# Two wide attention sites of a fused decoder: softmax division ahead of the transposes, value products with features on the partitions

## The chip, the cores and the metric

One Trainium2 chip, 8 cores, each running the same program on its own eighth of the batch (16 of 128 sequences of 64 tokens, 1024 tokens a core); no core talks to another. The time is the device time of the slowest core, in microseconds; the table below has it for three runs of the kernel before.

## The reference

Four decoder blocks in a row, all in f32, D = 128, 16 heads, 64 tokens a sequence:

```python
x = _L0_xattn_ref(x, ctx, ...)           # self, cross, FFN 128; heads of 8
x = _L1_xattn_ref(x, ctx, mask, mask...) # self, cross, FFN 512; heads of 64: the wide one
x = _L2_xattn_ref(x, ctx, ...)           # rotary self, cross, FFN 512; heads of 8
x = _L3_xattn_ref(x, ctx, ...)           # self, cross, mixture of 8 experts, top 2
```

Block 1 is the one that the change touches. Its attention, once causal over itself and once over the context:

```python
H, DK, DV = 16, 64, 64
scores = jnp.einsum('bhqd,bhkd->bhqk', q, k)          # q, k, v: x @ w + b, width 1024
if causal: scores = jnp.where(causal_mask, NEG_INF, scores)
scores = jnp.where(padding_mask[:, None, None, :], scores, NEG_INF)
attn = jax.nn.softmax(scores / math.sqrt(DK), axis=-1)
attn = jnp.nan_to_num(attn, nan=0.0, posinf=0.0, neginf=0.0)
out = jnp.einsum('bhqk,bhkd->bhqd', attn, v)
out = out.transpose(0, 2, 1, 3).reshape(Bq, Sq, H * DV)
return out @ wo + bo
```

## The kernel before, in words

A core's 1024 tokens are 8 units of 128 tokens (two sequences each), or 4 streams of two units. There are 8 attention sites, numbered 0 to 7, two a block; sites 2 and 3 are the wide ones (heads of 64), the others have heads of 8. One list of steps, `ORDER`, written by a planner, names every piece of work as `kind:site.unit` or `kind:site.stream`. Each engine walks the same list and does its own share of every step in that order, so the list sets the order of work within each engine, and semaphores order the engines among each other. TensorE (PE) writes to 4 banks of `work` (a ring: the k-th job takes bank k mod 4 and waits until its last reader is done) and to 4 banks of `sc` for scores. `warm:n` makes PE run n matmuls of no use, to keep it busy.

For a wide unit the steps are: `qk` (per stream; L742: 8 pairs of projections of 256 columns; ACT adds the query bias on L1060, VectorE (DVE) the key bias on L1266), `v` (L764: 8 matmuls of 64 tokens by 512 columns a stream; DVE adds the bias on L1325), `scores` (L788 masks, L799 products), `shift` (DVE: row maximum L1350, subtraction L1354, from `sc` into `probs`), `exp` (ACT, in place, L1105), `turn` (PE transposes `probs`, L849; ACT copies to `pT`, L1114), `sums` (DVE, L1359: row sums of `probs` after `exp`), `pv` (L866: for each of 8 head pairs 4 products of 64x64x64; the queries come out on the partitions), `scale` (DVE: reciprocal L1366, factor for rows without a key L1367, and two products out of PSUM into `att`, L1374), `out_turn` (PE transposes `att`, 8 of 128x128, L896; ACT copies to `attT`, L1130), `residual` (L910: 8 accumulating matmuls with the output weights) and `add` (DVE: L1399 and the statistics L1217, L1218). POOL does the layer norms (L1617, L1618, L1645, L1683, L1684).

`probs`, `pT` and `att` have two buffers, by unit's parity; `attT` has one. A f32 matmul appears in the trace as two records, a transpose as one. SyncE issues the weight loads in parts: part 1 is layer 1's, 4608 KB.

## Time and profile before

| | |
|---|---|
| median of 3 runs | 596.63 us (596.48 to 596.79) |
| the profiled execution | 600.15 us, span of its slowest core 598.3 us |
| spans of the cores | 594.5, 598.3, 588.6, 592.6, 579.3, 580.1, 579.4, 579.7 us |
| granted clock of the cores | 0.983 to 0.994 |
| busy share of the span | PE 92%, DVE 77%, ACT 53%, POOL 42% |
| HBM | 17.20 MB read, 3.83 MB written |

The profile is of core 1, the slowest. Its times are microseconds unless marked ns. PE is TensorE's matmuls, PEld its weight loads, L12 a line of the kernel. "Busy" counts the time in which at least one instruction of the engine runs; PE's records overlap each other, so that the mean duration of a record is longer than the distance between two. The chain is followed back from the last instruction, at each step to what released it or to the instruction before it on its engine.

### The profile page before, as it was taken

The numbers are of one execution on the slowest core, as the hardware profiler recorded it, in microseconds if no ns is written. First come the engines' busy times: TensorE is split into PE (matmuls) and PEld (weight loads), VectorE is DVE, ScalarE is ACT, GpSimd is POOL, SyncE is SP. The second block draws the span as 40 slices with busy tenths as digits, with TensorE's granted clock in tenths as the row PEclk, the third lists the DMA queues.
The fourth block names the chain that finished last, engine by engine and source line by source line (L and its number), as shares of the span: only waits on it lengthen the run. The fifth ranks groups of instructions, "written<-read, shape, count | busy, mean of one in ns | idle before, by whom it ended". The sixth has DMA issues, their size and how long they took to land.

```text
span 598.3 us, 18618 instructions; the slowest of 8 cores (579.3 to 598.3 us)
## 1 busy us (share of the span) xinstructions
PE 547.8 (92%) x7498; PEld 440.4 (74%) x7498; DVE 458.4 (77%) x1057; ACT 314.8 (53%) x638; POOL 249.1 (42%) x356
## 2 busy tenths in 40 slices
PE   3989889999999999998998999999999898679896
PEld 2666677787878779787786677777777776568896
DVE  3798999878987787887857989977799999414443
ACT  2475576465444345343444365678978653245352
POOL 2144557323300332021589857547454542701441
PEclk9999999999999999999999999999999989879899
DMA  8997000000000000000000700000000000110213
GB/s 179 290 293 62 1 3 2 1 2 3 2 2 2 3 2 1 3 3 1 2 1 2 283 2 3 2 1 2 3 3 3 2 2 1 51 41 15 62 47 101
DMA packets 14066, 22.21 MB, mean 37 GB/s; under 512 B 2472, under 2 KB 12208, under 8 KB 13344
## 3 DMA queue, kind: packets, MB, share of 16 engines
q1 hardware_dynamic: 12992, 19.00, 12.2%
q0 software_dynamic: 992, 2.05, 1.0%
q8 instruction: 61, 1.00, 0.7%
q14 instruction: 21, 0.17, 0.1%
HBM read 17.20 MB, written 3.83 MB: 35 GB/s over the span
## 4 chain that ended last, share of the span: by engine, by line
PE 57%; DVE 21%; ACT 6%; issue 6%; another core or an unknown queue 3%; POOL 3%; DMA 2%; SPq 1%; DVEq 0%; POOLq 0%; ACTq 0%
PE work L742 9%; PE work L849 6%; PE work L910 6%; DVE top L1350 5%; PE work L764 5%; DVE probs L1354 3%; PE work L866 3%; PE work L751 3%; PE sc L799 3%; PE work L880 3%; PE sc L981 3%; PE work L896 2%; PE work L990 2%; PE sc L827 2%
## 5 line engine op out<-in xcount | busy, mean ns | idle before, releaser
L1617 POOL TENSOR_SCALAR rstd<-stat 128x2 f32<-128x2 f32 x52 | 11.9, 229 | 212.4 <-DVE stat L1218 211.8
L1114 ACT ACTIVATE pT<-work 128x512 f32<-128x512 f32 x128 | 69.0, 596 | 43.9 <-PE work L849 43.7
L1350 DVE TENSOR_REDUCE top<-sc 128x16 f32<-128x1024 f32 x64 | 77.8, 1215 | 8.3 <-PE sc L827 6.0
L1105 ACT ACTIVATE probs<-probs 128x1024 f32<-128x1024 f32 x64 | 67.4, 1056 | 25.2 <-DVE probs L1354 24.9
L1354 DVE TENSOR_TENSOR probs<-sc,top 128x1024 f32<-128x1024 f32 x64 | 78.4, 1224 | 2.5
L1645 POOL TENSOR_SCALAR normed_more<-raw,stat,rstd 128x128 f32<-128x128 f32 x88 | 70.1, 805 | 2.9
L849 PE MATMUL work<-const,probs 128*128 128x128 f32 x512 | 68.0, 276 | 3.3 <-DVE att L1387 1.1
L849 PEld LDWEIGHTS work<-const,probs 128*128 128x128 f32 x512 | 56.5, 141 | 13.2 <-issue 7.2
L880 PEld LDWEIGHTS work<-v,pT 128*64 128x64 f32 x1536 | 48.7, 138 | 8.7 <-issue 6.8
L880 PE MATMUL work<-v,pT 128*64 128x18 f32 x1536 | 52.5, 212 | 1.2 <-ACT pT L1114 0.9
L1130 ACT ACTIVATE attT<-work 128x512 f32<-128x512 f32 (+1 forms) x64 | 26.1, 435 | 45.2 <-PE work L896 38.8
L910 PE MATMUL work<-w_sb,attT 128*128 128x128 f32 x320 | 46.3, 283 | 3.4 <-ACT attT L1130 1.3
L742 PE MATMUL work<-hT,w_sb 128*128 128x256 f32 x192 | 47.5, 380 | 0.0
L1266 DVE TENSOR_SCALAR keys<-work,col 128x256 f32<-128x256 f32 x64 | 30.8, 483 | 19.5 <-PE work L742 19.3
L910 PEld LDWEIGHTS work<-w_sb,attT 128*128 128x128 f32 x320 | 39.7, 191 | 7.2 <-issue 4.3
L1060 ACT ACTIVATE keys<-work,col 128x256 f32<-128x256 f32 x64 | 30.4, 475 | 26.8 <-PE work L742 26.5
L1712 POOL TENSOR_TENSOR keys<-kT,const 128x512 f32<-128x512 f32 x24 | 25.0, 1040 | 37.3 <-ACT kT L1070 28.3
L1618 POOL TENSOR_TENSOR rstd<-rstd,const 128x2 f32<-128x2 f32 x52 | 37.7, 725 | 4.3
L742 PEld LDWEIGHTS work<-hT,w_sb 128*128 128x128 f32 x192 | 35.7, 190 | 4.8 <-DVE keys L1266 0.2
L1049 ACT ACTIVATE hT<-work,col 128x256 f32<-128x256 f32 x44 | 24.6, 562 | 25.0 <-PE work L680 25.0
L1663 POOL DMA_INDIRECT expert_out<-c_tok,c_normed_more x19 | 18.2, 957 | 46.1 <-DVE c_tok L1578 44.2
L751 PE MATMUL work<-hT,w_sb 128*128 128x256 f32 x96 | 30.1, 425 | 6.3 <-DMA w_sb<-weights 5.3
(187 smaller groups left out, 1131.1 us busy)
## 6 DMA issues: line engine op xcount, KB each, us to landing
w_sb<-weights SPq DMA_DIRECT2D x1, 4608.0 KB, 22.1
w_sb<-weights SPq DMA_DIRECT2D x2, 2048.0 KB, 10.7
row<-rows SPq DMA_DIRECT2D x1, 1344.0 KB, 11.4
w_sb<-weights SPq DMA_DIRECT2D x1, 1280.0 KB, 23.0
slot_rows<-hid_late SPq DMA_DIRECT2D x1, 1235.0 KB, 34.3
c_normed_more<-slot_rows SPq DMA_DIRECT2D x19, 65.0 KB, 2.0
w_sb<-weights SPq DMA_DIRECT2D x1, 516.0 KB, 24.7
res<-x SPq DMA_DIRECT2D x4, 128.0 KB, 8.5
```

The source lines that it names most:

```text
L742: nc.tensor.matmul(bank[:, 0:SW], W(f"w{name}{a}", c * P, P), src[:, cols], start=True, stop=True).then_inc(ring.filled(job), 1)
L751: nc.tensor.matmul(bank[:, 0:SW], W(f"w{name}{a}"), src[:, s * SW:(s + 1) * SW], start=True, stop=True).then_inc(ring.filled(job), 1)
L849: i = nc.tensor.transpose(bank[:, c * P:(c + 1) * P], probs[:, u % 2, hp * P:(hp + 1) * P], ident)
L880: i = nc.tensor.matmul(bank[b * T:(b + 1) * T, hp * w:(hp + 1) * w], pT[:, u % 2, hp, b * T:(b + 1) * T], v8[:, (2 * (u % 4) + b) * HP + h ...
L910: i = nc.tensor.matmul(bank[:, 0:D], attT[:, c, :], W(f"wo{a}", c * D, D), start=c == 0, stop=c == chunks - 1)
L1105: nc.scalar.activation(probs[:, u % 2, :], probs[:, u % 2, :], ACT.Exp, scale=float(dk) ** -0.5).then_inc(exp_done, 1)
L1114: nc.scalar.activation(pT[:, u % 2, 4 * half:4 * half + 4, :], bank, ACT.Copy)\
L1266: nc.vector.tensor_scalar(kW[:, c, :], bank[:, 0:SW], COL(f"bk{a}", c), None, ALU.add)\
L1350: link(nc.vector.tensor_reduce(top[:, u % 2, :].rearrange("p (g j) -> p g j", g=RG), S4, X_AXIS, ALU.max))
L1354: nc.vector.tensor_tensor(probs4, S4, top4, ALU.subtract).then_inc(scores_read, 1)
L1618: nc.gpsimd.tensor_tensor(rstd[:, units], rstd[:, units], K("minus_half"), ALU.pow)\
L1645: i = nc.gpsimd.tensor_scalar(normed[:, u, :], src[:, u, :], stat[:, u, 0:1], rstd[:, u:u + 1], ALU.subtract, ALU.mult)
```

## The change

In the two wide sites the softmax division moves. A new step `weigh` on DVE sums the rows of `probs`, takes the reciprocal, multiplies in the factor for rows without a key, and multiplies all 1024 columns of `probs` in place. `turn` on PE waits for it. `pv` exchanges its operands, so that features come out on the partitions and queries on the columns: the result is already the transpose that the output projection wants. `out_turn` and `scale` are gone for these sites; a step `att` on ACT copies the two `pv` banks to `attT`. As the two sequences of a unit hold the two heads of a pair in opposite partition halves, `residual` runs once for each sequence (64 stationary columns), the second with a copy `wx` of the output weights whose halves are exchanged. That copy adds 2 x 1024 columns (2 x 512 KB) to layer 1's weights. `att` shrinks to 128 columns, and two small buffers of the routing, `own_expert` and `some_bias`, move into columns of `attT` that are free by then.

The list of steps is derived anew, for the whole kernel: 1102 steps before, 1085 after; the warm matmuls in it are 200 before and 193 after.

```diff
 ORDER = """
...
+ffn_up:0.1 turn:1.5 norm_turn:2.0 warm:8 qk:2.0 ffn_down:0.2 scale:1.5 ffn_down:0.3 pv:1.5 add:1.4 add:1.5
+exp:1.6 ctx_turn:3.0 norm:1.1 shift:2.0 exp:1.7 res:1.1 scores:2.0 fetch:4 norm:2.0 scale:1.6 shift:2.1
+ctx_rstd:0 turn:1.6 warm:1 pv:1.6 turn:1.7 rstd:2.1 v:2.0 weigh:2.0 exp:2.0 norm_turn:2.1 norm_turn:1.2
+exp:2.1 warm:6 ffn_up:0.2 rstd:1.2 qk:2.1 ffn_down:0.4 ffn_down:0.5 scale:1.7 turn:2.0 weigh:2.1 norm:1.2
+norm:2.1 add:1.6 add:1.7 pv:1.7 att:2.0 ctx_turn:3.3 shift:2.2 pv:2.0 add:2.0 scores:2.1 turn:2.1 ctx_turn:3.2
+residual:2.0 shift:2.3 exp:2.2 att:2.1 pv:2.1 res:1.2 norm_turn:1.3 v:2.1 weigh:2.2 norm_turn:2.2 ffn_up:0.3
...
+            if SITES[a]["wide"]:
+                put(f"wx{a}", w)
...
-        att = sb("att", [P, 2, H * DKB])
+        att = sb("att", [P, 2, D])
         attT = sb("attT", [P, HP, P])
+        attW = attT[:].rearrange("p c t -> p (c t)").rearrange("p (b c t) -> p b c t", b=2, t=T)
...
-                        pe.wait_ge(exp_done, NU * a + u + 1)
+                        if SITES[a]["wide"]:
+                            pe.wait_ge(weighed, WEIGH_N[(a, u)])
+                        else:
+                            pe.wait_ge(exp_done, NU * a + u + 1)
...
                                 for j in range(2):
-                                    keys = slice(j * T, (j + 1) * T)
                                     for b in range(2):
-                                        i = nc.tensor.matmul(banks[j][b * T:(b + 1) * T, hp * DKB:(hp + 1) * DKB],
+                                        keys, to = slice(j * T, (j + 1) * T), (j + b) % 2 * T
+                                        i = nc.tensor.matmul(banks[b][to:to + T, hp * T:(hp + 1) * T],
+                                                             vW[keys, 2 * (u % 2) + b, hp, :],
                                                              pT[keys, u % 2, hp, b * T:(b + 1) * T],
-                                                             vW[keys, 2 * (u % 2) + b, hp, :],
                                                              start=True, stop=True)
...
-                        chunks = HP if SITES[a]["wide"] else 1
-                        for c in range(chunks):
-                            if c % 4 == 0:
-                                ring.wait_read(pe, ("out_turn", a, u, c // 4))
-                            i = nc.tensor.matmul(bank[:, 0:D], attT[:, c, :],
-                                                 W(f"wo{a}", c * D, D), start=c == 0, stop=c == chunks - 1)
+                        if SITES[a]["wide"]:
+                            for b in range(2):
+                                ring.wait_read(pe, ("pv", a, u, b))
+                            for c in range(HP):
+                                for b, w in enumerate(("wo", "wx")):
+                                    i = nc.tensor.matmul(bank[b * T:(b + 1) * T, 0:D], attW[:, b, c, :],
+                                                         W(f"{w}{a}", c * D, D), start=c == 0, stop=c == HP - 1,
+                                                         skip_group_check=True)
...
+                        if kind == "att":
+                            for b in range(2):
+                                job = ("pv", a, u, b)
+                                bank = ring.wait_filled(act, job)
+                                nc.scalar.activation(attW[:, b, :, :], bank, ACT.Copy).then_inc(ring.read(job), 1)
...
-                    elif kind == "sums":
+                    elif kind == "weigh":
                         a, u = step[1:]
+                        den_u = den[:, u % 2, :]
+                        some_key = valid[:, int(SITES[a]["causal"]), u:u + 1]
 
                         dve.wait_ge(exp_done, NU * a + u + 1)
-                        link(nc.vector.tensor_reduce(den[:, u % 2, :], heads(probs[:, u % 2, :]), X_AXIS, ALU.add))
+                        link(nc.vector.tensor_reduce(den_u, heads(probs[:, u % 2, :]), X_AXIS, ALU.add))
+                        link(nc.vector.reciprocal(den_u, den_u))
+                        link(nc.vector.tensor_scalar(den_u, den_u, some_key, None, ALU.mult))
+                        nc.vector.tensor_tensor(heads(probs[:, u % 2, :]), heads(probs[:, u % 2, :]), over_keys(den_u),
+                                                ALU.mult).then_inc(weighed, 1)
...
-                            for half in range(2):
-                                job = ("pv", a, u, half)
-                                bank = ring.wait_filled(dve, job)
-                                r8 = den_u[:, half::2].rearrange("p (h o) -> p h o", o=1)
-                                nc.vector.tensor_tensor(
-                                    att[:, u % 2, 512 * half:512 * half + 512].rearrange("p (h d) -> p h d", d=DKB),
-                                    bank.rearrange("p (h d) -> p h d", d=DKB), r8.to_broadcast([P, 8, DKB]),
-                                    ALU.mult).then_inc(ring.read(job), 1)
```

## Rows read from the trace of the kernel before

**Rows 1.** The page's busy time by engine (busy us, share, instructions)

```profile
PE 547.8 (92%) x7498; PEld 440.4 (74%) x7498; DVE 458.4 (77%) x1057; ACT 314.8 (53%) x638; POOL 249.1 (42%) x356
```

**Rows 2.** Busy time by stage: window, length, each engine, granted clock, DMA, GB/s

```profile
0.00:102.00 102.00, 84.59 (x1202) 61.26 (x1203) 82.18 (x182) 55.28 (x109) 44.20 (x65) 1.00 0.51 122
102.00:305.00 203.00, 199.71 (x3148) 160.41 (x3147) 165.46 (x317) 92.84 (x171) 53.69 (x85) 1.00 0.01 2
340.00:500.00 160.00, 149.13 (x2232) 119.88 (x2232) 140.78 (x336) 110.72 (x210) 86.44 (x127) 0.99 0.01 3
500.00:598.30 98.30, 81.67 (x582) 73.01 (x582) 43.71 (x159) 40.41 (x118) 33.28 (x35) 0.91 0.17 48
```

**Rows 3.** Chain that ended last, by line, window 102 to 305 us

```profile
by line: PE work L742 27.3%; PE work L910 14.2%; PE work L764 14.2%; PE work L866 8.8%; PE work L849 8.4%; PE sc L799 8.4%; PE work L896 6.6%; PE sc L788 3.5%; PE work L927 1.8%; PE work L680 1.6%; issue 1.5%; PE work L880 1.5%; PE work L91
```

**Rows 4.** Pieces of that chain: start us, us, engine, line, records

```profile
183.32 6.91 PE work L742 x32
190.23 1.09 PE work L866 x64
191.32 1.98 PE work L910 x16
193.30 0.87 PE work L896 x8
...
199.00 1.79 PE work L910 x16
...
202.53 2.02 PE sc L799 x128
...
224.87 1.02 PE work L896 x8
```

**Rows 5.** Waits of DVE, window 102 to 305 us: total, times, longest

```profile
DVE keys L1266 <- PE work L742: 19.3, 52, 0.4
```

**Rows 6.** Timeline of PE and its weight loads: start us, us, instructions

```profile
194.59 0.14 PEld L764 LDWEIGHTS work<-w_sb,hT 128*64 128x64 f32 x2 [0.29 <-issue]
195.02 0.14 PEld L764 LDWEIGHTS work<-w_sb,hT 128*64 128x64 f32 x2 [0.28 <-issue]
...
450.05 0.69 PE L772 MATMUL work<-w_sb,hT 128*64 128x64 f32 x16
450.56 0.64 PE L772 MATMUL work<-w_sb,cT 128*64 128x64 f32 x16
```

**Rows 7.** Group of the warm matmuls, whole run (busy us, mean ns | idle before)

```profile
L707 PE MATMUL work<-quad_rows 128*128 128x256 bf16 x200 | 28.5, 286 | 1.2 <-DVE logits L1461 0.6 <-DVE scaled L1387 0.6
```

**Rows 8.** Groups by line and form, DVE, whole run (busy us, mean ns)

```profile
L1354 DVE TENSOR_TENSOR probs<-sc,top 128x1024 f32<-128x1024 f32 x64 | 78.4, 1224 | 2.5
L1350 DVE TENSOR_REDUCE top<-sc 128x16 f32<-128x1024 f32 x64 | 77.8, 1215 | 8.3 <-PE sc L827 6.0 <-PE sc L799 1.4
L1374 DVE TENSOR_TENSOR att<-work,den 128x512 f32<-128x512 f32 x32 | 20.6, 686 | 3.6 <-PE work L866 3.0 <-DVE den L1367 0.2
L1359 DVE TENSOR_REDUCE den<-probs 128x16 f32<-128x1024 f32 x16 | 19.4, 1211 | 0.6 <-ACT probs L1105 0.3
L1399 DVE TENSOR_TENSOR raw<-work,res 128x128 f32<-128x128 f32 x48 | 13.8, 288 | 11.7 <-PE work L910 11.0
L1367 DVE TENSOR_SCALAR den<-den,valid 128x16 f32<-128x16 f32 x16 | 3.9, 243 | 0.6
L1563 DVE COPY vW<-w_sb 128x512 f32 x19 | 8.1, 428 | 15.2 <-PE sc L981 6.2 <-issue 5.5 <-remote 3.5
L1454 DVE TENSOR_SCALAR c_normed_more<-c_tok,stat,rstd 128x128 f32<-128x128 f32 x8 | 3.5, 496 | 0.1
```

**Rows 9.** Groups by line and form, ACT, whole run (busy us, mean ns)

```profile
L1105 ACT ACTIVATE probs<-probs 128x1024 f32<-128x1024 f32 x64 | 67.4, 1056 | 25.2 <-DVE probs L1354 24.9
L1130 ACT ACTIVATE attT<-work 128x512 f32<-128x512 f32 x32 | 17.4, 595 | 38.8 <-PE work L896 38.8
```

**Rows 10.** DMA issues, layer 1's weights (size, us to landing)

```profile
w_sb<-weights SPq DMA_DIRECT2D x1, 4608.0 KB, 22.1
```

More of the change, by code:

```diff
@@ new lines @@
+norm:2.1 add:1.6 add:1.7 pv:1.7 att:2.0 ctx_turn:3.3 shift:2.2 pv:2.0 add:2.0 scores:2.1 turn:2.1 ctx_turn:3.2
+residual:2.0 shift:2.3 exp:2.2 att:2.1 pv:2.1 res:1.2 norm_turn:1.3 v:2.1 weigh:2.2 norm_turn:2.2 ffn_up:0.3
+add:2.1 exp:2.3 residual:2.1 rstd:2.2 qk:2.2 weights:3 res:2.0 weigh:2.3 scores:2.2 res:2.1 ffn_down:0.6
+rstd:1.3 norm:1.3 turn:2.2 ffn_down:0.7 fetch:5 turn:2.3 norm:2.2 pv:2.2 shift:2.4 shift:2.5 att:2.2 rstd:3.0
+pv:2.3 att:2.3 add:2.2 residual:2.2 res:1.3 exp:2.4 v:2.2 weigh:2.4 norm_turn:3.0 exp:2.5 rstd:2.3
@@ new lines @@
+norm_turn:2.3 add:2.3 norm:3.0 residual:2.3 qk:2.3 weigh:2.5 scores:2.3 turn:2.4 shift:2.6 norm_turn:3.1
+qk:3.0 exp:2.6 shift:2.7 weigh:2.6 ctx_stats:1 turn:2.5 norm:2.3 add:2.4 pv:2.4 att:2.4 res:2.3 pv:2.5
+residual:2.4 exp:2.7 att:2.5 v:2.3 weigh:2.7 residual:2.5 add:2.5 res:2.2 shift:3.0 turn:2.6 scores:3.0
+att:2.6 weights:2 pv:2.6 qk:3.1 turn:2.7 rstd:3.1 norm:3.1 exp:3.0 residual:2.6 norm_turn:3.2 shift:3.1
+rstd:3.2 norm:3.2 weigh:3.0 scores:3.1 add:2.6 fetch:6 rstd:3.3 res:3.0 weigh:3.1 exp:3.1 pv:2.7 norm:3.3
@@ new lines @@
+att:2.7 res:3.1 turn:3.0 qk:3.2 residual:2.7 shift:3.2 res:3.2 exp:3.2 add:2.7 v:3.0 turn:3.1 pv:3.0 rstd:4.0
+norm:4.0 shift:3.3 fetch:7 rstd:4.1 pv:3.1 att:3.0 norm_turn:3.3 weigh:3.2 add:3.0 weigh:3.3 att:3.1
+residual:3.0 ctx_rstd:2 scores:3.2 exp:3.3 v:3.1 turn:3.2 shift:3.4 turn:3.3 qk:3.3 pv:3.2 res:4.0 shift:3.5
+weigh:3.4 residual:3.1 exp:3.4 scores:3.3 exp:3.5 add:3.1 att:3.2 weigh:3.5 pv:3.3 add:3.2 residual:3.2
+norm:4.1 v:3.2 res:4.1 residual:3.3 att:3.3 add:3.3 shift:3.6 norm_turn:4.0 turn:3.4 res:3.3 turn:3.5 att:3.4
@@ new lines @@
+ffn_down:1.5 ctx_norm:0 res:5.1 k:4.0 q:4.0 stats:6.2 rstd:6.1 stats:6.3 v:4.0 ffn_up:1.3 scores:4.0
+ctx_norm:1 ctx_norm:2 norm:6.1 rstd:5.2 res:4.3 warm:3 norm_turn:6.1 exp:4.0 norm:5.2 shift:4.0 warm:5 q:4.1
+k:4.1 res:5.2 shift:4.1 ffn_down:1.6 ffn_down:1.7 res:6.0 turn:4.0 exp:4.1 v:4.1 rstd:5.3 rstd:6.2 norm:6.2
+norm:5.3 stats:6.4 stats:6.5 scores:4.1 turn:4.1 exp:4.2 shift:4.2 pv:4.0 warm:8 out_turn:4.0 scale:4.0
+res:5.3 norm_turn:6.2 turn:4.2 weights:5 shift:4.3 k:4.2 q:4.2 residual:4.0 pv:4.1 stats:6.6 scale:4.1 pv:4.2
@@ new lines @@
+exp:6.6 exp:6.7 v:6.3 scores:7.0 res:10.0 turn:6.6 turn:6.7 shift:7.0 add:6.4 residual:6.4 exp:7.0
+out_turn:6.5 v:7.0 scale:6.6 pv:6.6 load:1 norm_turn:10.1 rstd:10.1 residual:6.5 turn:7.0 load:2 out_turn:6.6
+pv:6.7 norm:10.1 add:6.5 rstd:10.2 q:7.1 residual:6.6 shift:7.1 add:6.6 exp:7.1 pv:7.0 scores:7.1 scale:6.7
+norm_turn:10.2 weights:4 res:9.3 scale:7.0 shift:7.2 ctx_turn:7.3 out_turn:6.7 norm:10.2 k:7.2 q:7.2 turn:7.1
+shift:7.3 res:10.1 store:0 add:6.7 out_turn:7.0 exp:7.2 residual:6.7 v:7.1 rstd:10.3 pv:7.1 exp:7.3 scale:7.1
@@ L602, in decoder_stack @@
         OUT_N = {x: n + 1 for n, x in enumerate([s[1:] for s in steps if s[0] == "out_turn"])}
+        WEIGH_N = {x: n + 1 for n, x in enumerate([s[1:] for s in steps if s[0] == "weigh"])}
         def wait_pv(engine, a, u):
@@ L611, in wait_att @@
         def wait_att(engine, a, u):
-            sites = [k for k in range(8) if SITES[k]["out"]]
+            sites = [k for k in range(8) if SITES[k]["out"] and not SITES[k]["wide"]]
             n = NU * sites.index(a) + u - 2
             pa, pu = sites[n // NU], n % NU
-            ring.wait_filled(engine, ("out_turn", pa, pu, 1 if SITES[pa]["wide"] else 0))
+            ring.wait_filled(engine, ("out_turn", pa, pu))
         def token_major(tokens):
```

249 lines of the change are left out of this document (100 added, 149 removed).

## The prediction

> **What bounds the kernel now.** I read the page's head first, then the busy time by stage, then, for the stage the change touches, the chain of work that ended last, the waits, and last the durations by form. The page says PE 92% and DVE 77% [rows 1]; both are averages over unlike stages. By stage [rows 2] the reader is to see that the wide stage (layer 1, sites 2 and 3, about 102 to 305 us, 203 us long) is different from the rest: PE is busy 199.7 of 203.0 us (98.4%), DVE 165.5 (81.5%), ACT 92.8, POOL 53.7. In the narrow stage of 340 to 500 us PE has 93.2% and DVE 88.0%, so there both limit. The chain within the wide stage [rows 3] is TensorE nearly throughout, and "issue" is 1.5% of it. That PE is full and not merely overlapped is seen in the pieces of the chain: 32 records of the 256-column projections take 6.91 us, 216 ns each, and the next piece starts where they end [rows 4], at a granted clock of 1.00, its level of 2.4 GHz [rows 2].
>
> The Trainium skill, Perfetto Trace Analysis, Identifying the Most-Contended Engine, says that matmul busy share is no good measure and that the share of LDWEIGHTS should be used; by that this stage is 160.4 of 203.0 us, 79%, and DVE with 81.5% would be the more contended engine. The even pitch of the chain's pieces speaks for PE here; the rule's outcome is what the first rival below works out from rows.
>
> DVE's idle time matters as the second limit. Of its 37.5 idle us in the stage, 19.3 are short waits for the projection matmuls (52 of them, at most 0.4 us) [rows 5]: DVE empties every other bank of a step "qk" at PE's pace and can do nothing else in its fixed order. So DVE is held for about 165.5 + 19.3 = 184.8 of 203 us, 91%.
>
> **The change, part by part.** There are 16 wide units (8 in each of sites 2 and 3).
>
> *The attention output's transposes go.* Each unit issued 8 of them on PE; in the chain 8 take 0.87 us, and 1.02 us where they follow a tiled step (64-column or 64-row tiles) [rows 4]. The excess belongs to leaving the tiled step and will fall on whatever follows instead. Removed: 16 x 0.87 = 13.9 us, all in a stage whose end PE sets. Upper bound 16 x 1.02 = 16.3.
>
> *The output projection is halved in width.* 8 full matmuls (16 records, 1.79 us a unit) become 16 of 64 stationary columns, 128 moving ones: 32 records. No row has that size. Around it: the narrow value projection (64 moving columns) starts its next 16 records 0.51 us later, 32 ns a record; the wide one (512) loads weights for two records every 0.43 us, 215 ns a record [rows 6]. The straight line between them gives 58 ns at 128 columns, so 32 x 58 = 1.86 us, 0.07 more; 16 units: +1.1. Bounds: 32 x 54 = 1.72 (half of the 108 ns that a 128-column record has at the 216 for 256), a gain of 1.1 in all, and 32 x 112 = 3.58 if the two column halves did not overlap, +28.6. The rows lie close to the first, since both neighbours do overlap.
>
> *Tiled steps.* After a tiled step the next full step is longer: projection 1.98 after a value product against 1.79, transposes 1.02 against 0.87 [rows 4], so 0.15 to 0.19 us each time. Counted through both lists from "qk:2.0" to "residual:3.7", changes from tiled to full go from 26 to 29, all changes of form from 57 to 66. I take +0.5 us (3 x 0.17); bounds 0 and 9 x 0.17 = 1.5.
>
> The Trainium skill, TensorEngine Tiling (Array Packing), Key Properties, says that changing the tiling mode drains the engine, and it speaks against this change, which makes one more step tiled. The trace agrees with such a cost, at 0.15 to 0.19 us; were each of the 16 projections to cost a switch, it would be +2.7 us in place of +0.5.
>
> *The value products.* 32 matmuls of 64x64x64 as before (64 records, 1.09 us), operands exchanged, and the four array quadrants now visited so that neighbours share a column half. No row has this order; the score products, in the old order, take 2.02 for 128 records [rows 4], 1.01 for 64. I take 0, the shapes being equal; bounds: 1.01 (a gain of 1.3 in all), and on the other side two-way in place of four-way overlap, 64 x 32 ns (the narrow value projection's pace, two-way and of 64 columns too [rows 6]) = 2.05, +0.96 a unit, +15.4.
>
> *Warm matmuls.* The new list has 7 between "scores:2.0" and "scores:3.0", where the old one has none; 28.5 us for 200 of them [rows 7] is 0.14 each: +1.0. They stand where the list's author expects PE to wait, so bounds 0 and 1.0.
>
> PE's sum: -13.9 + 1.1 + 0.5 + 1.0 = -11.3 us; for the whole stage 199.7 - 11.3 = 188.4 busy.
>
> *DVE.* Per unit the two scalings out of PSUM go, 2 x 0.686 = 1.37 us; the row sum 1.21, reciprocal and factor (0.24 each) stay but move ahead of the transposes; a product over 1024 columns in SBUF comes. By form it is the score shift, 1.224 [rows 8]; bounds: 1024 columns at the copy's pace of 512 in 0.428, 0.86, and 1.22 times 496/288 (the slowest form of 128 columns against the usual one [rows 8]), 2.1. So DVE has -0.15 a unit, -2.4 in all (from -8 to +12), 163.1 left. It is in cover as long as PE is behind; it is the thing that comes next.
>
> *The moved wait.* "turn" on PE now waits for "weigh" instead of "exp". Behind it on PE stand all later steps. One unit's wait lengthens by 1.21 + 0.24 + 0.24 + 1.22 = 2.9 us, while behind the value product the 1.37 and the transposes' 0.87 go. The buffer of probabilities is held for shift 1.215 + 1.224 [rows 8], exp 1.06 [rows 9], weigh 2.9, transposes 0.9: 7.3 us, and comes round every two units, some 25 us; no limit. On ACT two copies of a unit out of PSUM (0.595 each) replace two copies (0.595 each) [rows 9]: 0; ACT is 46% busy. The SBUF of the routing masks moves, with no new wait: 0. The weight load of layer 1 grows by two matrices of 512 KB; 4608 KB land 22.1 us after issue [rows 10], so about +4.9 us; the core moves 122 GB/s in the first 102 us and 2 after it [rows 2], so the loads are over well before the stage: 0 (it would show if PE waited for part 1).
>
> *What is late next.* With PE at its present 98.4% the stage would take 188.4/0.984 = 191.5 us, 11.5 less. But then DVE would be at 163.1/191.5 = 85%, and held for 182.4 us, 95%. A line between the two stages of [rows 2] (DVE 81.5%, PE 98.4%; DVE 88.0%, PE 93.2%) gives for a stage of S us a DVE share of 163.1/S and a PE share of 98.4 - 0.8 x (DVE share - 81.5); 188.4/S meets it at S = 194.9 (DVE 83.7, PE 96.6). Gain 8.1 us. I choose this over the full 11.5 because DVE's held time is so near.
>
> *The list outside the stage.* Every stage is reordered: 1102 steps against 1085, warm matmuls 200 against 193. PE idles 17.4 of the first 102 us, 10.9 in 340 to 500, and 16.6 after 500 [rows 2]; a new order may win or lose some of that. I take 0, with 5 us either way.
>
> **Sum.** Against the profiled execution: 600.15 (span 598.3 and 1.85 around it) - 8.1 = 592.05. The median of the runs shown is 596.63, 3.5 below the profiled one, so 596.63 - 8.1 = 588.5 us.
>
> **The rivals.** (1) DVE takes over. If every DVE wait but those for the value product (3.0 [rows 8]) stays, as its fixed order suggests, the stage is 203 - 2.4 - 3.0 = 197.6 long: -5.4, 591.2 us. For it: held 91% today. Against: part of DVE's waits are waits for a PE that is behind, and shrink with it. (2) PE stays full and the new list also saves idle time elsewhere: -11.5 and up to 7 more, 578 to 585. (3) The new list costs elsewhere what the stage gains, for instance in the narrow stages where DVE and PE both limit: 596 to 600. (4) Slower: the new quadrant order in the value products halves their overlap. Place: PE in each wide "pv"; price +15.4 against -11.3, so +4.1, 600.7 us. It decides from 1.09 + 11.3/16 = 1.80 us a unit on. For it: no row shows the order. Against: equal shapes, and two separate banks as before.
>
> **How the numbers follow.** Forecast 0.56 at 588.5 (own range 584.5 to 592.5); rival 1 0.17; rival 2 0.11; rival 3 0.10, half of it within 0.2%; rival 4 0.06. The range of 578 to 596 leaves out rival 4, two thirds of 3 and the end of 2, some 0.17. Faster by over 0.2% (below 595.4; 0.2% is about what a measurement can tell from no change): 0.56 + 0.17 + 0.11 = 0.84; within it 0.05; slower 0.11.
>
> **What would show it.** In the profile after: no transposes of "att"; projection 32 records in about 1.9 us (3.6 would be the missing overlap); value product 1.1 us for 64 records (2.05 is rival 4); "weigh" product near 1.22; the stage near 195 us, with DVE held more than PE idles. PE idle above 5% in it would be rival 1. I am wrong if the stage keeps 203 us, or if the time moves outside it by more than 5 us.

## The result, and the profile after

The changed kernel takes 614.14 us (median of 5 runs, 605.62 to 643.74), the kernel before 596.79 beside it (596.48 to 600.66). The ratio is 1.023, 95% interval 1.0171 to 1.0288: slower, where a gain was forecast (588.5, range 578 to 596).

In some runs a pair of cores (0 and 1, 2 and 3, and so on) works at a granted clock well under the others', so from here on an "undisturbed" core or run is one without such a pair (mean clock under 0.96), and steps are compared on undisturbed cores only.

The page of the kernel after, of its slowest core; answers to [rows 1] and [rows 10]:

```profile
PE 545.0 (89%) x7619; PEld 430.0 (70%) x7619; DVE 453.0 (74%) x1041; ACT 319.2 (52%) x640; POOL 252.1 (41%) x356
...
q8 instruction: 62, 1.02, 0.7%
...
PE 55%; DVE 21%; issue 10%; ACT 5%; DMA 3%; POOL 3%; another core or an unknown queue 2%; DVEq 0%; SPq 0%; ACTq 0%; POOLq 0%
...
L754 PE MATMUL work<-hT,w_sb 128*128 128x256 f32 x96 | 29.5, 431 | 10.1 <-DMA w_sb<-weights 9.1
...
w_sb<-weights SPq DMA_DIRECT2D x1, 5632.0 KB, 24.8
```

PE is less busy than before by 2.8 us and yet the span is 13.8 us longer (612.1 against 598.3). The two pages are of cores with different mean clocks, 0.964 (core 7) and 0.983; core 1 after, at 0.985, has PE busy for 532.6 us. "DMA 3%" in the chain and the 9.1 us that L754, the narrow projections, waited for weights are the first thing to see; 2.3 of the 9.1 are a wait at 6.5 us of a kind that the kernel before has too, 6.7 are new, at 344 us. Cores and clocks of that run:

```profile
core 1: 584.3 us, clock 0.985
core 2: 603.9 us, clock 0.936
core 3: 609.7 us, clock 0.937
core 4: 593.8 us, clock 0.983
```

The stages, kernel after, core 1 (window, length, PE, PEld, DVE, ACT, POOL busy, clock, DMA, GB/s). The first is the wide stage, from its first projection to its last output projection; it answers to the second of [rows 2]:

```profile
98.60:298.80 200.20, 191.59 (x3296) 146.69 (x3294) 163.09 (x299) 92.87 (x171) 55.51 (x83) 1.00 0.01 2
...
320.00:340.00 20.00, 12.31 (x131) 9.18 (x129) 11.29 (x24) 7.09 (x14) 11.34 (x18) 0.77 0.62 211
340.00:360.00 20.00, 19.09 (x290) 14.75 (x288) 18.06 (x42) 9.11 (x19) 12.96 (x19) 0.98 0.01 2
```

The same stretches of the kernel before, core 4:

```profile
100.20:301.90 201.70, 200.14 (x3155) 161.19 (x3154) 165.07 (x317) 93.10 (x171) 54.44 (x86) 1.00 0.01 2
...
320.00:340.00 20.00, 18.89 (x245) 13.94 (x244) 18.76 (x44) 8.94 (x16) 17.95 (x26) 1.00 0.61 211
```

Over the eight cores before, the wide stage is 201.7 to 204.1 us, mean 203.2. After, cores 0, 1 and 4 take 200.2 to 200.5. PE's work in it fell by 8.6 us (200.14 to 191.59), the stage by 3. And at 320 us, behind the stage, PE loses 6.6 us and clock. On cores 2 and 3 the stage took 218.5 and 221.5 us. What holds core 1 behind 320 us is one row of the chain and one of PE's timeline:

```profile
320.54 15.50 DMA w_sb<-weights
336.08 3.78 PE L754 MATMUL work<-hT,w_sb 128*128 128x256 f32 x8 [6.60 <-DMA w_sb<-weights]
```

The new list has step `weights:5` (on PE: wait for part 5 of the weights) ahead of `shift:4.3 k:4.2`; the old one had it some 145 steps later, behind `out_turn:5.3`. The DMA itself did not move (about 62% DMA share at 320 to 340 us in both). PE's wait at this step is 4.0 to 6.7 us on the eight cores.

### The profile page after: what moved, and what is told of

It reads as the page before. It is cut to its first block, busy times and chain, and to the rows that moved or that the text cites. A ratio compares the mean times of both kernels' runs of the same rounds, so it can differ in the third digit from the quotient of the medians.

```text
span 612.1 us, 18808 instructions; the slowest of 8 cores (584.3 to 612.1 us)
## 1 busy us (share of the span) xinstructions
PE 545.0 (89%) x7619; PEld 430.0 (70%) x7619; DVE 453.0 (74%) x1041; ACT 319.2 (52%) x640; POOL 252.1 (41%) x356
## 3 DMA queue, kind: packets, MB, share of 16 engines
q8 instruction: 62, 1.02, 0.7%
## 4 chain that ended last, share of the span: by engine, by line
PE 55%; DVE 21%; issue 10%; ACT 5%; DMA 3%; POOL 3%; another core or an unknown queue 2%; DVEq 0%; SPq 0%; ACTq 0%; POOLq 0%
PE work L745 8%; PE work L855 5%; PE work L904 5%; DVE top L1350 4%; PE work L886 4%; PE work L754 4%; PE work L767 3%; DMA w_sb<-weights 3%; PE work L988 3%; PE sc L830 2%; PE work L872 2%; PE work L997 2%; PE sc L979 2%; PE sc L802 2%
## 5 line engine op out<-in xcount | busy, mean ns | idle before, releaser
L855 PE MATMUL work<-const,probs 128*128 128x128 f32 x512 | 69.6, 282 | 4.3 <-ACT hid_late L1157 1.3
L1634 POOL TENSOR_SCALAR normed_more<-raw,stat,rstd 128x128 f32<-128x128 f32 x88 | 71.9, 826 | 2.5
L855 PEld LDWEIGHTS work<-const,probs 128*128 128x128 f32 x512 | 58.0, 144 | 17.8 <-issue 9.0
L886 PEld LDWEIGHTS work<-v,pT 128*64 128x64 f32 x1536 | 50.2, 141 | 9.8 <-issue 7.6
L754 PE MATMUL work<-hT,w_sb 128*128 128x256 f32 x96 | 29.5, 431 | 10.1 <-DMA w_sb<-weights 9.1
L1652 POOL DMA_INDIRECT expert_out<-c_tok,c_normed_more x19 | 18.2, 957 | 47.9 <-DVE c_tok L1567 45.2
L1019 ACT ACTIVATE keys<-kT,const 128x256 f32<-128x256 f32 x48 | 21.9, 503 | 24.2 <-POOL kT L1694 23.7
L1168 ACT ACTIVATE hid_late<-sc,tile_bias 128x128 f32<-128x128 f32 x76 | 21.1, 380 | 24.2 <-remote 6.7
L904 PE MATMUL work<-w_sb,attT 128*64 128x128 f32 x512 | 33.2, 283 | 0.5 <-ACT attT L1128 0.5
## 6 DMA issues: line engine op xcount, KB each, us to landing
row<-rows SPq DMA_DIRECT2D x1, 1344.0 KB, 11.3
```

What stands on the lines that cost most here:

```text
L754: nc.tensor.matmul(bank[:, 0:SW], W(f"w{name}{a}"), src[:, s * SW:(s + 1) * SW], start=True, stop=True).then_inc(ring.filled(job), 1)
L855: i = nc.tensor.transpose(bank[:, c * P:(c + 1) * P], probs[:, u % 2, hp * P:(hp + 1) * P], ident)
L886: i = nc.tensor.matmul(bank[b * T:(b + 1) * T, hp * w:(hp + 1) * w], pT[:, u % 2, hp, b * T:(b + 1) * T], v8[:, (2 * (u % 4) + b) * HP + h ...
L904: i = nc.tensor.matmul(bank[b * T:(b + 1) * T, 0:D], attW[:, b, c, :], W(f"{w}{a}", c * D, D), start=c == 0, stop=c == HP - 1, skip_group_ ...
L1634: i = nc.gpsimd.tensor_scalar(normed[:, u, :], src[:, u, :], stat[:, u, 0:1], rstd[:, u:u + 1], ALU.subtract, ALU.mult)
```

## The experiments

Six sets of runs, each beside the kernel before on the same chip. Medians of undisturbed runs, in brackets how many; "w5_late" is the changed kernel with `weights:5` moved back, and the base of the rest. None of the 6 runs of turns_back (608.9 to 641.0 us) was undisturbed, so it is read by its undisturbed cores alone.

| set | before | kernels |
|---|---|---|
| 1 | 598.2 (17) | changed, again 607.6 (5); w5_late 599.1 (7) |
| 2 | 597.7 (9) | zero_data 594.9 (5); no_product 594.4 (2); whole_residual 595.5 (1) |
| 3 | 599.8 (1) | before_w5_early 609.3 (4); before_swapped 598.9 (5); w5_swapped 596.8 (2); w5_straight 601.0 (2) |
| 4 | 598.6 (6) | w5_shifted 599.5 (1); w5_halves 597.2 (2) |
| 5 | 597.6 (10) | w5_place88 594.8 (2); w5_place21 601.2 (3) |
| 6 | 599.2 (8) | place88_twin 590.8 (5); place88_zero 596.0 (5) |

**The moved wait, undone and put into the kernel before.**

The changed kernel once more, and w5_late:

> The changed kernel once more, unaltered, to see how often and on which cores the granted clock of 0.81 comes in the wide stage. Theory A (the change's own denser TensorE work brings it): at least two of five runs have a core whose mean clock is under 0.95, and the median stays over 605 us, while the kernel before, on the same chip, has none. Theory B (it is a state of the chip that comes to any kernel): the kernel before shows such cores too, or this kernel shows none and its runs lie near 600 us. Both expect the PE wait of 6.6 us at the step weights:5 on every core.

```diff
 ORDER (after)
-norm_turn:6.2 turn:4.2 weights:5 shift:4.3 k:4.2
+norm_turn:6.2 turn:4.2 shift:4.3 k:4.2
-norm_turn:10.2 weights:4
+norm_turn:10.2 weights:4 weights:5
```

> The changed kernel with one step of the list moved: weights:5 (PE's wait for the second half of the experts' weights) from the first units of site 4 to directly behind weights:4, where the weights have long landed. Nothing else differs. Theory 1 (the early wait costs what the chain shows): the 6.6 to 7 us wait of PE at L754 and the clock of 0.58 to 0.85 that follows it are gone, 7 to 10 us less than the unaltered kernel in runs with alike clocks; router, first matmul, on an undisturbed core at 481 us in place of 488. Theory 2 (the wait is hidden by the layer norms of POOL that are late there anyway): under 2 us.

Measured: the changed kernel again 608.27, ratio 1.0166 (1.0078 to 1.0253); w5_late 602.09, ratio 1.0025 (0.9966 to 1.0083). On undisturbed runs 607.6 against 599.1, so the one step costs 8.5 us. (The repeat has the wait at 4.0 to 7.3 us on its cores.) w5_late, core 1:

```profile
99.60:300.20 200.60, 191.33 (x3295) 146.48 (x3294) 163.02 (x299) 92.87 (x171) 55.43 (x83) 1.00 0.01 2
...
320.00:340.00 20.00, 18.48 (x275) 14.43 (x274) 18.58 (x40) 10.28 (x20) 18.10 (x27) 1.00 0.62 212
```

The clock is back at 1.00, PE's 18.5 of 20 us as before. The wide stage didn't change, as it shouldn't.

```diff
 ORDER (before)
-shift:4.3 out_turn:4.0 warm:5 k:4.2
+shift:4.3 out_turn:4.0 warm:5 weights:5 k:4.2
-out_turn:5.3 weights:5 pv:5.4
+out_turn:5.3 pv:5.4
```

> The kernel before with one edit: step weights:5 moved from behind out_turn:5.3 to ahead of k:4.2, where the changed kernel has it. If the wait for part 5 of the weights is what the moved step costs: PE waits 5 to 7 us for the DMA in site 4 on every core, the granted clock of the 40 us behind it falls under 1.00, and the time rises by 5 to 9 us, to 603 to 607. If site 4's other waits hide it: within 1 us of before.

Measured: median 611.46, ratio 1.0057 (0.9986 to 1.0127), because in this set 10 of the 11 runs of the kernel before had a pair at a low clock. Undisturbed it is 609.3 (4 runs) against 599.8 (a single run), 9.5 us more and a little over the 5 to 9 forecast; the spans of undisturbed cores of all runs agree, in the median 603.8 against 594.2 us on cores 0 to 3 and 590.8 against 579.5 on cores 4 to 7. Core 1 shows the wait, which is 5.8 to 9.6 us over the cores:

```profile
341.41 3.78 PE L751 MATMUL work<-hT,w_sb 128*128 128x256 f32 x8 [7.95 <-DMA w_sb<-weights]
```

So the moved wait costs 8.5 to 9.5 us, shown by taking it out of one kernel and putting it into the other. On most cores that is more than the wait itself; the granted clock of 320 to 340 us falls with it, to 0.77 on core 1 of the changed kernel, but no run separates the two. This is nearly the whole loss of undisturbed runs (607.6 - 598.2 = 9.4). Where 8.1 us of gain were forecast, w5_late has none by its slowest cores (599.1 against 598.2) and little by the spans of all undisturbed cores: 576.7 against 579.7 us on cores 0 to 3, 592.2 against 593.4 on cores 4 to 7.

**Code and list apart.** A mechanical rewriting of each list for the other code (`sums`/`scale` become `weigh`/`att`, or back). For the old code with the new list it moves wide steps past each other and what these compute isn't the reference's; only its time is read.

> The engine code of the changed kernel with the old list: sums dropped and weigh put directly behind exp, att in the place of scale, wide residual moved ahead of the next pv where that stood first, some add steps moved back behind their residual. weights:5 is late again. If the code gives what the prediction's TensorE sum says (11 us less work) and the list was the loss: 588 us, at most 597. If DVE takes over with any list: 592 to 600, with PE idle over 5% in the wide stage. If the new matmul forms bring the lower clock, cores under 0.95 appear here and some runs lie over 605 us.

> The engine code of the kernel before with the new list: weigh written back as sums, att as scale, and an out_turn directly ahead of each wide residual; three scale steps, three add steps and one out_turn stand a few places from where that rule would put them, since it would otherwise lock up. It keeps the early weights:5. If the list carries the loss, this one is slower than the kernel before by the 6.6 us wait and more, 603 to 612 us, with the wide stage 12 us longer than the changed kernel's for the 128 transposes. If the lower clock comes from the list, cores under 0.95 appear here; if from the new matmul forms, none.

Measured: 659.03 (ratio 1.1017, 1.0952 to 1.1082) and 677.06 (1.1291). Both expectations missed by over 60 us: PE now waits for DVE, in the first kernel 12.0 us ahead of the value projections and 11.1 ahead of the transposes of `probs`, between 100 and 330 us of core 5. Nothing follows on either part, except that code and list can't be priced apart here.

**Is PE or DVE the bound of the wide stage?**

```diff
 (turns_back; wide residual, behind the waits for the value product)
+for c in range(8):
+    nc.tensor.transpose(bank[:, c % 4 * P:(c % 4 + 1) * P], W(f"wo{a}", c * P, P), ident)
 (no_product; "weigh": the product for heads 0 and 1 alone)
-nc.vector.tensor_tensor(heads(probs[:, u % 2, :]), heads(probs[:, u % 2, :]), over_keys(den_u), ...
+nc.vector.tensor_tensor(heads(probs[:, u % 2, :])[:, 0:2, :], ..., over_keys(den_u)[:, 0:2, :], ...
```

> w5_late with eight 128x128 transposes put back ahead of each of the 16 wide residuals, into the residual's own bank, which the residual then overwrites (before had as many there, L896, 0.87 us a unit). Theory 'PE bounds the wide stage, and its gain was lost to something else': +13.9 us, about 611 on undisturbed cores. Theory 'the list's DVE chain bounds the wide stage, so that PE's saving had been waited away': PE's idle time takes most of it in, +0 to +6 us, 598 to 605. On the clock: if it falls to 0.81 because the transposes' pauses between value product and residual are gone, no pair is at 0.95 or less any more; if not, about half of the runs still have one.

> w5_late with the DVE's product of probabilities and reciprocal sums done for the first 2 of 16 heads alone (1.28 us becomes about 0.2 us a unit, 17 us less DVE work over 16 units; the output leaves the division out for the other heads). Theory 'the DVE chain sum, reciprocal, product, transposes is what bounds the wide stage': the stage on undisturbed cores shrinks from 201 us by 6 to 12 us and the time with it, 587 to 594. Theory 'PE bounds it and the weights of site 4 or the clock take the gain': the stage shrinks by under 2 us, time 595 to 602.

Measured, wide stage on undisturbed cores: turns_back 210.5 to 211.5 us, mean 210.9; no_product 195.0 to 198.0, mean 196.5; w5_late 197.4 to 201.2, mean 199.5. Core 1 of turns_back:

```profile
100.50:311.70 211.20, 205.54 (x3424) 160.37 (x3422) 164.09 (x299) 93.00 (x171) 56.40 (x84) 1.00 0.01 2
```

Core 1 of no_product:

```profile
100.80:295.80 195.00, 190.11 (x3296) 147.20 (x3294) 149.31 (x299) 92.86 (x171) 53.11 (x83) 1.00 0.01 2
```

14.2 us more of PE work lengthen the stage by 11.4; 13.7 us less of DVE work shorten it by 3, where 6 to 12 or under 2 were expected. So PE is still the main bound and DVE a weak second one. Of the 2.8 us that turns_back doesn't pay, some 2 are pauses of PE without a wait, the subject of the next part, which its longer stream happens to have fewer of: 2.7 us a core in the mean against 4.8 in w5_late. Its core 1, whose counterpart in w5_late has 5.7:

```profile
PE work L873 <- issue: 2.9, 2, 1.7
```

Then why had 8.6 us less PE work gained only 3 to 4? One more experiment on DVE:

```diff
-    tensor_tensor over 16 heads, then_inc(weighed, 1)
+    twice over 8 heads, each then_inc(weighed, 1)
-  pe.wait_ge(weighed, WEIGH_N[(a, u)])             # ahead of both halves of "turn"
+  pe.wait_ge(weighed, 2 * WEIGH_N[(a, u)] - 1 + half)  # ahead of each half
```

> w5_late with the wide product of probabilities and reciprocal sums done in two halves of 8 heads, each with its own count of the semaphore, and the transposes waiting for their own half: the first four transposes of a unit may start some 0.6 us earlier; DVE gets 16 more instructions of fixed cost (1.28 us becomes 2 x about 0.7, +2 us of DVE in the stage). If the wait for the product holds TensorE: stage 196 to 198 instead of 199.8 us and the time 1 to 3 us less than w5_late's 599 on undisturbed cores. If not: the stage stays at 199 to 202, or grows by DVE's 2 us.

Measured: stage 199.4 to 200.9, mean 200.4. The wait for the whole product isn't it.

**Pauses at fixed places of TensorE's stream.** The longest idle times of PE in the wide stage, rows of its timeline, w5_late, core 1:

```profile
159.47 0.27 PE L926 MATMUL work<-w_sb,hid_early 128*128 128x128 f32 x1 [1.06 <-issue]
165.43 0.57 PE L873 MATMUL work<-pT,vW 64*64 64x64 f32 x23 [1.80 <-issue]
223.81 0.34 PE L873 MATMUL work<-pT,vW 64*64 64x64 f32 x7 [1.45 <-issue]
267.40 0.34 PE L873 MATMUL work<-pT,vW 64*64 64x64 f32 x5 [1.39 <-issue]
```

Of the stage's 9.3 us of idle time, 5.7 come in four pieces that wait for nothing that the profile shows, three of them in the middle of a value product (64 records, of which 23, 7 and 5 are left). Core 0 has the last three at the same counts, and so has core 1 of the changed kernel. Not every core pauses at each place: core 6 of w5_late has only the last two and a short one, 2.9 us in all. The kernel before has such pauses too, 0.9 us in all on core 4 and 1.3 to 2.9 on the other seven, six of which pause for 1.3 to 1.6 in one value product. Core 4, and core 1:

```profile
178.73 0.92 PE L799 MATMUL sc<-keys 64*64 64x64 f32 x46 [0.26 <-issue]
204.42 1.16 PE L910 MATMUL work<-w_sb,attT 128*128 128x128 f32 x9 [0.66 <-issue]
...
280.57 0.34 PE L866 MATMUL work<-vW,pT 64*64 64x64 f32 x6 [1.56 <-issue]
```

If they belong to the instruction stream, instructions put in ahead must move them by as many:

```diff
 ORDER (w5_late; ahead of the wide stage)
-warm:28
+warm:37
```

> w5_late with 9 more matmuls in a warm step ahead of the wide stage (warm:28 becomes warm:37), at a place where TensorE waits anyway: every later TensorE instruction stands further back in the program. In w5_late each core pauses 0.8 to 1.9 us in the wide value product with 23, 7 and 5 of its 64 records left, near 165, 223 and 267 us, without a wait. If the pauses belong to places of the instruction stream, they now come the same number of instructions earlier in the work, with more records left or in another step, the same on all cores. If they belong to what the work meets at that moment (a bank, a transfer, a port), they stay at 23, 7 and 5. The time stays within 3 us of w5_late on undisturbed cores (stage 197 to 202 us).

Core 1 of w5_shifted:

```profile
164.56 0.34 PE L803 MATMUL sc<-keys 64*64 64x64 f32 x7 [1.60 <-issue]
170.66 0.69 PE L873 MATMUL work<-pT,vW 64*64 64x64 f32 x32 [1.62 <-issue]
215.29 0.48 PE L746 MATMUL work<-hT,w_sb 128*128 128x256 f32 x1 [0.44 <-issue]
229.18 0.46 PE L873 MATMUL work<-pT,vW 64*64 64x64 f32 x16 [0.94 <-issue]
247.88 1.58 PE L905 MATMUL work<-w_sb,attT 128*64 128x128 f32 x25 [0.59 <-issue]
273.24 0.46 PE L873 MATMUL work<-pT,vW 64*64 64x64 f32 x14 [1.34 <-issue]
286.51 1.42 PE L905 MATMUL work<-w_sb,attT 128*64 128x128 f32 x22 [0.22 <-issue]
```

23, 7, 5 became 32, 16, 14: 9 more each, exactly the 9 matmuls. Counted from the start, the pauses stand at the same number of PE's records in both kernels, whatever work is there; core 1 of w5_shifted, records up to each (busy time in windows from 0):

```profile
0.00:170.65 170.65, 149.46 (x2189) 0.97 0.30 80
0.00:215.28 215.28, 193.35 (x2936) 0.98 0.24 64
0.00:229.17 229.17, 206.29 (x3185) 0.98 0.23 60
0.00:247.87 247.87, 224.37 (x3434) 0.98 0.21 56
0.00:273.23 273.23, 248.39 (x3933) 0.98 0.19 51
```

In w5_late they stand at 2065, 2189, 3185 and 3933 (8 less on cores 2 and 4, whose traces hold 8 records fewer in all). The distances of the five above are 747, 249, 249 and 499, those of w5_late 124, 996 and 748: all are multiples of 124.5 matmul records to within one (each with its weight load, 249 instructions and a few others). The DMA view fits: the page's instruction queue q8 moves 62 packets of 1.02 MB in sum, 16 KB each, for PE's 7619 records: one per 123. In 155 to 170 us of w5_late, core 1, it is the only traffic:

```profile
DMA  0000010000000000000020000000002000000000
...
q8 instruction: 3, 0.05, 1.5%
```

Each of the 40 slices is 0.375 us, so the packets lie near 157, 162.6 and 166.4 us; PE resumes at 159.47 and 165.43, 2.3 to 2.8 us behind the first two. The same trace has one packet at 221.1 and one at 265.0 us, 2.8 and 2.4 us ahead of the ends of the other two pauses. That q8 carries TensorE's instructions is read from these counts and times. The Trainium skill, Runtime: NRT & Kernel Launch, Instruction fetch mechanics, says that the sequencer fetches its next instructions in 16 KiB blocks (256 instructions) and that crossing a block is mostly hidden. The block size agrees with the 124.5 records and the 16 KB; "hidden" holds here at most places, and not at the four above, where the pause is 1.06 to 1.80 us.

From both kernels I read this rule: 124.5 matmuls don't pass in less than some 3.5 us (220.25 to 223.81 and 263.87 to 267.4 in w5_late). It is a rule of thumb and no fixed floor: the stretch ahead of record 2065, which takes core 1 of w5_late 3.5 us with its pause, takes core 6 of the same run 2.2 (154.2 to 156.4 us) without one, and why a core escapes is open. A value product with its neighbours, at 18 ns a record, asks for 2.2. Worked out over all 125 shifts with these paces, the pauses of the wide stage would sum to 1.7 us at 88 matmuls more, 5.9 at 0, and 7.8 at 21. Both ends were run:

```diff
 (PE, step "warm"; w5_place88: warm:28 becomes warm:8, n = 108; w5_place21: warm:28 stays, n = 21)
+for _ in range(n):
+    nc.tensor.matmul(bank[:, 0:T], some[:, 0:P], some[:, 0:T], start=True, stop=True)
```

> w5_late in which the warm step of 28 matmuls ahead of the wide stage becomes 8 such matmuls and 108 short ones (64 columns): all later work stands 88 matmuls further on in TensorE's stream. A rule read from w5_late and w5_shifted: no stretch of 124.5 matmuls between two of the fixed places (2189 plus multiples of 124.5) passes in less than some 3.5 us; what is missing is a pause. Over all shifts from 0 to 124 that rule gives the wide stage pauses of 1.7 us in sum at 88, against 5.9 at 0 and 7.8 at 21. If the places are the cause: the pauses without a wait fall from 4.3 to 5.7 us a core to 1 to 2.5 us, the stage from 199.8 us to 195.5 to 198 on undisturbed cores, and the time of undisturbed runs from 599 to about 595 to 597. If DVE's chain or the list bounds the stage: the pauses fall, but the stage stays within 1 us of 199.8.

> w5_late with 21 short matmuls (64 columns) behind the warm step of 28: all later work 21 matmuls further on in TensorE's stream, the shift at which the rule forecasts the most pauses, 7.8 us in sum. If the places are the cause: 6 to 9 us of pauses a core, stage 201 to 203 us. If they cost nothing that isn't waited elsewhere: stage within 1 us of 199.8.

Measured: place21 stage 201.2 to 203.4, mean 201.9 (core 1: six pauses, 6.6 us); place88 194.5 to 195.2 on all eight cores, mean 194.9 (core 1: two, 1.0 us), below the 195.5 to 198 expected. Waits of PE, w5_place88, core 1:

```profile
PE sc L807 <- issue: 0.7, 1, 0.7
...
PE work L909 <- issue: 0.3, 1, 0.3
```

> w5_place88 unaltered, a second time. Undisturbed runs 593 to 597, 1 to 4 us under before's undisturbed ones; wide stage 194.5 to 195.5 us on undisturbed cores. Some half of the runs with a pair of cores under a mean clock of 0.96, if the chip is like the earlier ones.

Measured: 592.32 us, ratio 0.9793 (0.9714 to 0.9871), stage 194.8 to 195.7, undisturbed 590.8 against 599.2. Core 1:

```profile
97.30:292.50 195.20, 191.47 (x3296) 147.68 (x3294) 162.67 (x299) 92.86 (x171) 55.49 (x83) 1.00 0.01 2
```

The same PE work as in w5_late, 5.5 us less idle. This version beats both kernels in undisturbed runs; the first time (set 5) it was 2.8 us better on 2 undisturbed runs only, and 608.7 in the median of all 7, 5 of which had a pair at a low clock. The spans of undisturbed cores say the same both times: 6.3 and 7.8 us under the kernel before in set 5 (cores 0 to 3 and 4 to 7), 8.1 and 8.2 in set 6.

**The clock of pairs.** The changed kernel, core 2 (columns as above):

```profile
103.80:120.00 16.20, 15.67 (x255) 13.06 (x255) 13.28 (x31) 7.71 (x15) 3.94 (x7) 1.00 0.01 3
...
125.00:280.00 155.00, 153.74 (x2181) 119.03 (x2182) 114.32 (x200) 64.82 (x121) 29.50 (x44) 0.81 0.01 2
280.00:322.30 42.30, 39.88 (x836) 30.88 (x836) 31.90 (x63) 18.11 (x32) 19.57 (x29) 0.98 0.01 3
```

0.81 of the 2.4 GHz level for 155 us of an unbroken load, on cores 2 and 3 together, while core 1 keeps 1.00; it costs these cores some 20 us. Six kernels asked what brings it, these two first.

> w5_late with the wide residual in the form of before: 8 matmuls over whole 128-wide chunks into 128 rows, in place of 16 over halves into 64 rows each (the output leaves the pairing of heads and features out, so it isn't the reference's). Both forms take 1.8 to 2.0 us a unit, so the time of undisturbed cores stays within 2 us of w5_late's. If the pairs of 64-row matmuls are what draws the clock down, no pair of cores is under 0.95, fast median 595 to 599; if it is the value product's quadrants or the density of the stage, about half of the runs still have one, fast median about 602.

> The kernel with weights:5 late (w5_late), in whose wide units the reciprocal sum is multiplied by 0.0 instead of by the some-key column: the same instructions of the same shapes, but the transposes, value products and att copies of the two wide sites carry zeros, and the residual product has a zero operand. The output leaves those two sites' attention out. In w5_late 7 of 14 runs had a pair of cores at a mean granted clock of 0.947 or less, which costs its cores some 24 us in the wide stage. Theory 'the clock falls by what the array's data draw': no pair of cores under 0.95 in any run, fast median 595 to 599, every core's wide stage some 200 us. Theory 'the clock falls by how many matmuls of which form the array does, whatever is in them': pairs at 0.81 through the wide stage in about half of the runs as in w5_late, fast median about 602.

```diff
 (before_swapped, w5_swapped: operands of the wide value product exchanged)
-nc.tensor.matmul(out, vW[...], pT[...])   <->   nc.tensor.matmul(out, pT[...], vW[...])
 (w5_straight)
-keys, to = slice(j * T, (j + 1) * T), (j + b) % 2 * T;  banks[b]
+keys, to = slice(j * T, (j + 1) * T), b * T;            banks[j]
 (zero_data, place88_zero)
-nc.vector.tensor_scalar(den_u, den_u, some_key, None, ALU.mult)
+nc.vector.tensor_scalar(den_u, den_u, 0.0, None, ALU.mult)
```

> The kernel before with one edit: in the wide value product the two operands change places, so that the values are loaded into the array and the probabilities stream through it, as in the changed kernel. Both are 64x64, so instructions, banks and times stay the same; each 64x64 block of the result comes out transposed, and the output leaves the right placing of features out. If the values as the loaded operand are what brings a pair of cores to a granted clock of 0.81 through the wide stage: pairs at a mean clock of 0.947 or less in about half of the runs, fast median about 602 instead of 598. If it is the list or anything else: at most as many such pairs as the kernel before has beside it (2 of 11 runs in the call before, both of them far slower ones, over 640 us), median within 1 us of before.

> w5_late (the changed kernel, weights:5 behind weights:4) with the wide value product's operands put back as before: the probabilities are loaded, the values stream. Same counts, banks and quadrants; the blocks of the result come out transposed, so the output leaves the right placing of features out. If the loaded operand is what draws the clock down: no pair of cores at 0.947 or less, median 595 to 599. If not: such pairs in about half of the runs or more, as in w5_late and its other variants (7 of 14, 6 of 6, 5 of 6, 4 of 6), median about 602 to 612.

> w5_late with the wide value product's matmuls put back into the quadrants and banks of before (output rows by batch, bank by half of the keys) with the new operands; the output leaves the pairing of heads and halves out. Tells whether the crossed quadrants (keys half j into output half j+b) cost time or clock: if they do, the unit's value product (1.09 to 1.16 us for its 32 in the changed kernel) gets shorter or the pairs at 0.947 or less vanish, median 595 to 599; if not, both stay as in w5_late.

> w5_place88 with the reciprocal sums of the wide sites multiplied by 0.0, so that transposes, value products, att copies and one operand of the residual carry zeros: same instructions, and the output leaves those sites' attention out. If what the array's data draw is what lowers the clock: at most 1 run with a pair under 0.96. If it is the instructions alone: as many as in place88_twin beside it.

Runs with a pair under 0.96: set 2, whole_residual 5 of 6, turns_back 6 of 6, no_product 4 of 6, zero_data 1 of 6, before 2 of 11. Set 3: before 10 of 11, before_swapped 3 of 8, w5_swapped 5 of 7, w5_straight 4 of 6, before_w5_early 3 of 7. Set 6: place88_twin 1 of 6, place88_zero 1 of 6, before 3 of 11. So none of the new forms (residual, order of operands, quadrants) is needed for it, since the kernel before has it as well, on one occasion in nearly every run; and none of them, taken back, removes it. Leaving out set 3 and the two rewritten lists, kernels with the changed code and their data had it in 38 of 68 runs and the kernel before in 7 of 62; with zeros 2 of 12. So the change may well make it more frequent, which is a cost that the medians of undisturbed runs leave out; but set 6 has it the other way (1 of 6 against 3 of 11), so how much of this is the change and how much the occasion isn't shown. That the data matter would fit set 2 (1 of 6 with zeros, 15 of 18 without), but the direct pair of set 6 (1 and 1 of 6) doesn't show it: this stays open. On the stage the forms cost little: whole_residual 199.7 in the mean, zero_data 200.0, w5_straight 200.5 to 202.4 and w5_swapped 200.8 to 203.8, the upper ends on cores whose granted clock in the stage was 0.99.

## Why the prediction was wrong, point by point

- **What bounds the kernel** (PE in the wide stage): right; turns_back shows it, at 11.4 of 14.2 us, and more with its fewer pauses.
- **Transposes, output projection, value product**: right in size a unit. The new projection takes 1.90 us a unit behind a value product and 1.75 elsewhere (1.86 forecast), the value product 1.09 to 1.16 (1.09 forecast). Rows of the chain, kernel after, core 1:

```profile
193.92 1.16 PE work L872 x64
195.08 1.90 PE work L904 x32
200.47 1.75 PE work L904 x32
```

- **PE's sum**: -8.6 in place of -11.3 (core 4 before to core 1 after; other cores of the kernel before have up to 0.4 us more). The projections of 256 columns, which the sum didn't touch, grew by 1.5 us in the more frequent of their two forms, and the value products, taken at 0, from 18.2 to 19.0. Their rows, before (core 4) and after (core 1):

```profile
L742 PE MATMUL work<-hT,w_sb 128*128 128x256 f32 x192 | 47.5, 380 | 0.0
...
L745 PE MATMUL work<-hT,w_sb 128*128 128x256 f32 x192 | 49.0, 384 | 0.6 <-DVE keys L1266 0.4
```

  The warm matmuls are 10 in the stage, not 7, some 1.6 us for 1.0. That the projections grew because more of them stand behind a tiled step, so that "tiled steps +0.5" was too small, is likely and not shown.
- **DVE**: -2.0 (165.07 to 163.09) for -2.4; the product is 1.277 us, not 1.224. Right.

```profile
L1364 DVE TENSOR_TENSOR probs<-probs,den 128x1024 f32<-128x1024 f32 x16 | 20.4, 1277 | 0.6
```

- **What is late next**: 194.9 us forecast, 200.2 measured on core 1. Both terms were short: PE busy 188.4 forecast and 191.6 measured, PE idle 6.5 (3.4%, from a line between two stages) and 8.6 measured (4.3%). Of these 8.6, 5.4 are pauses without a wait, which the line knew nothing of; the rest, 3.2, is half of what it gave. The row of the pauses was there, "issue" at 1.5% of the chain [rows 3], 3 us, and I passed over it. With the pauses moved away the stage is 194.9 and 195.2 us, and that this is the forecast's number is luck: PE is then busy for 191.5 us, 3 more than forecast, and idle for 3.7, 3 less. Only the DVE share (83.3% for 83.7) was right. The window of [rows 2] also ends about 1 us ahead of the stage of its core, so that 203.0 and 199.7 are each about 1 us short.
- **The list outside the stage: "I take 0, with 5 us either way"**: the step that failed most, and that turned the sign. I compared counts of steps, not the places of waits. `weights:5` stands in the diff some 145 steps earlier, and the trace of before shows the transfer that it waits for under way at 320 to 340 us (DMA 0.61), where the step now stood; on core 1 PE arrived there at 329.5 us and the data at 336. It cost 8.5 to 9.5 us, outside the 5 allowed for. "The weight load: 0 (it would show if PE waited for part 1)" held for part 1; parts 4 and 5 I did not price.
- **Rivals**: (4), quadrants, refuted by the 1.09 to 1.16 us. (1), DVE takes over, is at most 3 us (no_product). (2), the new list saves idle time elsewhere too, has nothing for it in w5_late. (3), the list costs elsewhere what the stage gains, is the nearest in kind, but it meant stages where DVE and PE both limit, and its price of 596 to 600 misses the changed kernel's 607.6; w5_late is within it at 599.1. It had 0.10.
- **The granted clock** had no term; I read 1.00 in the stage and took it as given. 3 of the 5 runs of the first measurement of the changed kernel had a pair at a low clock and 1 of 6 of the second, which is likely why the first median (614) is 6 us over the second (608).

## What to carry to other kernels

When a list is derived anew, diff the places of every wait for a transfer, one by one, and set each against the time at which its data land in the trace of before: this is a subtraction, and here it was nearly the whole loss of undisturbed runs. When a change makes a stretch of TensorE's stream denser (many 64-wide matmuls in a row), look for idle time without a releaser in the middle of a step, count records to it on two cores, and try a few dozen cheap matmuls ahead of the stage: the stage of the same code was 5 us shorter or 2 longer by that alone. And when a measured stage meets its forecast, compare the terms too: here two misses of 3 us cancelled.

## What the runs showed of the hardware

- TensorE pauses without a wait at places 124.5 matmul records apart, or a multiple of that, where a dense tiled step (18 ns a record) asks for the stretch in 2.2 us: stretches that end in such a pause took some 3.5 us, and one of them 2.2 on a core that did not pause. The pauses of core 1 are 0.2 to 1.8 us. Their record counts are those of the program, the same on the cores that pause there, and move with it (9 inserted: 9 later).
- A pair of neighbouring cores may be granted 0.81 for 155 us while other cores of its die keep 1.00. The Trainium skill, TensorE: Matmul & The Clock Gate, Part 1, tells of a peak-current limit that takes the whole die to 13/16 of the clock (0.81) once three of its cores run dense matmuls; the level agrees, but here all eight cores ran them and it took pairs.
- A wait for a transfer of 4.0 to 7.3 us on the cores cost 8.5 us in the time. On a core where it was 6.6 us, the granted clock of the 20 us around it was 0.77 in place of 1.00.
